# First stage by halves of the tokens: chained scans over 1024 columns, elementwise work on VectorE

### What is the reference?

```
ek = exp(min(side, 30)); ekv = ek * side; euk = exp(min(u + side, 30))      # per channel decay[m, batch]
num = fwd_scan(ekv) + bwd_scan(ekv) - ekv + euk * side
den = fwd_scan(ek)  + bwd_scan(ek)  - ek  + euk
cond = sigmoid(x) * (0.8 + 0.2 sigmoid(sum(cond_512)))[batch] * num / max(den, 1e-8)         # module m = 0, 1
xh = cond0 @ W_in + b;  gate_x, gate_a = sigmoid(block_diag(xh))
mag = exp(-8 gate_a softplus(a));  angle = a_imag * gate_a
h_t = mag_t * exp(i angle_t) * h_(t-1) + sqrt(1 - mag^2) * gate_x * xh      # complex, 128 channels
x1 = x + [re h, im h] @ W_out + b
```

### What does the change do?

All token arrays are laid out as halves of 512 tokens (two batches) with both channel chunks inside, so that a half is 1024 adjacent columns. For each module, half and source VectorE runs one forward scan over 1024 columns, with a decay array (`chains`) that is zero at each start of a batch; ScalarE multiplies the result by 1 - decay^2, except at each batch's last column; VectorE runs one backward scan over it in place. That gives forward + backward - own value, so the joining operation goes. GpSimd fills zeros and constants only, and its former elementwise work of this stage goes to VectorE. The maximum with 1e-8 goes to ScalarE, as a Relu with biases. The recurrence too runs by halves, between the scans of the modules, and the two dummy runs of matmuls ahead of its products are 12 and 20 long for each half. Instead of the last ratio, the weight loads wait for `cond1`.

```diff
-WARM = {"x_h": 18, "lru_out": 26, "qkv": 13, "pv2": 7, "pv3": 8, "head1": 13, "tiles1": 8, "fold1": 33}
+WARM = {"x_h": 12, "lru_out": 20, "qkv": 13, "pv2": 7, "pv3": 8, "head1": 13, "tiles1": 8, "fold1": 33}
 SLICES = KC * B
+CHAINS = ((0, 0), (1, 0), (0, 1), (1, 1))
+SCALED = tuple((m, h, n) for h in range(NH) for m in range(2) for n in range(2))
+EUK = ((0, 0), (1, 0), (0, 1), (1, 1))
...
+EXP_MAX = float(np.exp(np.float32(30.0)))
...
-            for c in range(KC):
-                sp.dma_start(side[:, c], d["sideT"][:, c]).then_inc(sem(f"side_in{c}"), 16)
+            for h in range(NH):
+                sp.dma_start(side[:, h], d["sideT"][:, h]).then_inc(sem(f"side_in{h}"), 16)
...
-            sp.wait_ge(sem("ratio"), 2 * KC)
+            sp.wait_ge(sem("cond1"), NH)
...
-            for c in range(KC):
-                pool.wait_ge(sem(f"side_in{c}"), 16)
-            for c in range(KC):
-                pool.wait_ge(sem("ek"), c + 1)
-                signal(g.tensor_tensor(ekv[:, c], ek[:, c], side[:, c], ALU.mult), "ekv")
-            own_terms(0)
+            link(g.memset(resets[:], 1.0))
+            link(g.memset(resets[:, 0:HALF:S], 0.0))
+            for w in range(4):
+                last = g.memset(chains[w][:, 0:T + 1:S], 0.0)
+            signal(last, "chains_zero")
...
-            for c in range(KC):
-                newton_product(0, c)
-            for c in range(KC):
-                add_own(0, c)
-
-            own_terms(1)
-            for c in range(KC):
-                finish_denominator(c)
-            pool.wait_ge(sem("norm"), 1)
-            signal(g.tensor_tensor(gate_x, gate_x, norm, ALU.mult), "gate")
-            add_own(1, 0)
-            pool.wait_ge(sem("gated"), 1)
-            pool.wait_ge(sem("sincos"), 2)
-            signal(g.tensor_tensor(t1, xi, sn, ALU.mult), "turned")
-            add_own(1, 1)
-            for c in range(KC):
-                newton_product(1, c)
-            pool.wait_ge(sem("lru_scan"), 1)
-            for n in range(NH):
-                half = slice(n * HALF, (n + 1) * HALF)
-                signal(g.tensor_tensor(t1[:, half], xi[:, half], sn[:, half], ALU.mult), "turned_back")
-            for c in range(KC):
-                num, r = scratch[c][0], scratch[c][3]
-                signal(g.tensor_tensor(num, num, r, ALU.mult), "num_r")
```

More of the change, by code:

```diff
@@ L171, in lane @@
             return region[:, n * T:(n + 1) * T]
[L174 to L179, removed]
+        sets = [[lane(5 * m + n) for n in range(5)] for m in range(2)]
+        pair = [lane(10 + n).rearrange("p (k n) -> p k n", k=KC) for n in range(2)]
+        gates = [lane(12 + n).rearrange("p (k n) -> p k n", k=2) for n in range(2)]
+        size = lane(14).rearrange("p (k n) -> p k n", k=2)
+        chains = [region[:, 15 * T + w * (T + 1):15 * T + (w + 1) * (T + 1)] for w in range(4)]
+        at = 15 * T + 4 * (T + 1)
+        wg_bd = region[:, at:at + 512].rearrange("p (g k n) -> p g k n", g=2, k=KC)
+        assert at + 512 <= 20 * T
+        turn, angle, by_cos, by_sin = (work[:, n * T:(n + 1) * T].rearrange("p (k n) -> p k n", k=2) for n in range(4))
+        w_in = work[:, 4 * T:4 * T + 512].rearrange("p (k n) -> p k n", k=KC)
+        w_out = work[:, 4 * T + 512:5 * T].rearrange("p (k n) -> p k n", k=KC)
         gu_w = [region[:, 0:L0.experts * KC * L0.gu_cols].rearrange("p (e k n) -> p e k n", e=L0.experts, k=KC),
@@ L549, in _ @@
             pe.wait_ge(sem("tf_read"), 1)
[L550 to L554, removed]
+            def into_state(h):
+                pe.wait_ge(sem("inverse"), 2 * h + 1)
+                keep_warm(7, WARM["x_h"])
+                pe.wait_ge(sem("cond0"), h + 1)
                 for m in range(2):
                     for k in range(KC):
-                        last = mm(bank[:, 2 * n + m], w_in[:, k, m * P:(m + 1) * P], cond[:, k, toks],
-                                  start=k == 0, stop=k == KC - 1)
+                        last = mm(bank[:, 2 * h + m], w_in[:, k, m * P:(m + 1) * P], cond[:, h, k], start=k == 0, stop=k == KC - 1)
@@ L643, in split_up @@
                         last = products(bank[:, 2 * n + g], [[a[:, g, k] for a in w] for k in range(KC)],
-                                        [[a[:, k, cols] for a in c_split] for k in range(KC)], True, True)
+                                        [[a[:, n, k] for a in c_split] for k in range(KC)], True, True)
                     last.then_inc(sem(f"shared_up{l.index}"), 1)
@@ L823, in _ @@
                 for k in range(KC):
-                    last = mm(bank[:, t, 0:QKV], cond[:, k, t * P:(t + 1) * P], w_qkv[:, k], start=k == 0, stop=k == KC - 1)
+                    last = mm(bank[:, t, 0:QKV], cond[:, t // 4, k, (t % 4) * P:(t % 4 + 1) * P], w_qkv[:, k], start=k == 0, stop=k == KC - 1)
                 last.then_inc(sem("qkv_psum"), 1)
@@ L875, in _ @@
             link(fn(lru[:, 2:3], lru[:, 1:2], ACT.Exp, scale=-1.0))
-            def own_exp(m, c):
-                act.wait_ge(sem("uk"), m * KC + c + 1)
-                e = scratch[c][4]
-                signal(fn(e, e, ACT.Exp), "euk")
[L883 to L890, removed]
-                    signal(fn(r, r, ACT.Exp, scale=-1.0), "inverse")
+            signal(fn(lru[:, 3:4], lru[:, 2:3], ACT.Ln, bias=1.0), "softplus")
@@ L917, in _ @@
                 for m in range(2):
-                    last = fn((xr, xi)[m][:, n * HALF:(n + 1) * HALF], bank[:, 2 * n + m], ACT.Identity,
-                              bias=chan[:, COL_BIN + m:COL_BIN + m + 1])
+                    last = fn(pair[h][:, m], bank[:, 2 * h + m], ACT.Identity, bias=chan[:, COL_BIN + m:COL_BIN + m + 1])
                 signal(last, "xh")
-                if n == 0:
-                    for c in range(KC):
-                        own_exp(1, c)
-            warm(ACT.Sigmoid)
@@ L1063, in _ @@
                 for k in range(KC):
-                    last = fn(cond[:, k, n * HALF:(n + 1) * HALF], bank[:, 2 * k + n], ACT.Copy)
+                    last = fn(cond[:, n, k], bank[:, 2 * k + n], ACT.Copy)
                 signal(last, "attT")
-            sigmoid_x("x3")
+            for h in range(NH):
+                sigmoid_x(h, "x3")
             router_exp(L1)
@@ new lines, in backward @@
+            def backward(m, h, n):
[4 more added lines that the diff above has]
+                e = sets[m][2].rearrange("p (k n) -> p k n", k=KC)
+                if m == 0:
+                    dve.wait_ge(sem(f"side_in{h}"), 16)
+                for c in range(KC):
+                    u = chan[:, COL_U + m * KC + c:COL_U + m * KC + c + 1]
+                    last = v.tensor_scalar(e[:, c], side[:, h, c], u, 30.0, ALU.add, ALU.min)
+                signal(last, "uk")
@@ L1175, in make_cond @@
-                    signal(ins, f"cond{m}")
-            for c in range(KC):
-                denominator(0, c)
+                    signal(v.tensor_tensor(cond[:, n], cond[:, n], ratio[:, m % 2, n], ALU.mult), f"cond{m}")
+            own_exponent(0, 0)
+            key_min(0)
[6 more added lines that the diff above has]
+            numerator(0, 0)
             link(v.tensor_scalar(gain[:, 0], tf[:, 1], 0.2, 0.8, ALU.mult, ALU.add))
@@ L1180, in _ @@
             signal(v.tensor_scalar(gain[:, 1], gain[:, 0], -1.0, None, ALU.mult), "tf_read")
-            for c in range(KC):
-                link(v.tensor_copy(gains[:, c * B:(c + 1) * B], gain[:, 0]))
-            for c in range(KC):
-                numerator(0, c)
+            for b in range(B):
+                out = gains[:].rearrange("p (h c b) -> p h c b", h=NH, c=KC)[:, b // 2, :, b % 2]
+                last = v.tensor_copy(out, gain[:, 0, b:b + 1].broadcast_to((P, KC)))
+            link(last)
@@ L1194, in _ @@
-            for c in range(KC):
-                divide(0, c)
-            make_cond(0)
-            for c in range(KC):
-                own_exponent(1, c)
-            for c in range(KC):
-                denominator(1, c)
-            numerator(1, 0)
-            dve.wait_ge(sem("turns"), 1)
-            for b in range(B):
-                cols = slice(b * S, (b + 1) * S)
-                last = v.tensor_tensor_scan(t1[:, cols], ones[:, 0:1].broadcast_to((P, S)), t0[:, cols], 0.0, ALU.mult, ALU.add)
@@ L1227, in _ @@
-            signal(last, "lru_scan")
-            for n in range(NH):
-                a = slice(n * HALF, (n + 1) * HALF)
-                link(v.tensor_tensor(t0[:, a], xr[:, a], cs[:, a], ALU.mult))
-                link(v.tensor_tensor(t2[:, a], xr[:, a], sn[:, a], ALU.mult))
-                link(v.tensor_tensor(gate_x[:, a], xi[:, a], cs[:, a], ALU.mult))
-                link(v.tensor_tensor(norm[:, a], t2[:, a], gate_x[:, a], ALU.add))
-                dve.wait_ge(sem("turned_back"), n + 1)
-                signal(v.tensor_tensor(mag[:, a], t0[:, a], t1[:, a], ALU.subtract), "h")
@@ L1237, in _ @@
-            for c in range(KC):
-                divide_late(c)
-            for n in range(NH):
```

(10 more changed lines are left out.)

229 lines of the change are left out of this document (51 added, 178 removed).

### Where does the old version spend its time?

The page is one execution under the profiler, slowest core; times in us unless marked ns, Lnnn a source line. Parts: engine busy times, 40 slices in busy tenths (PEclk is TensorE's granted clock), DMA queues, the critical chain, the costliest instruction groups (busy, mean ns, idle before and its releaser), DMA issues.

```text
span 654.4 us, 7546 instructions
## 1 busy us (share of the span) xinstructions
PE 468.5 (72%) x1924; PEld 315.2 (48%) x1925; DVE 426.0 (65%) x841; ACT 186.7 (29%) x384; POOL 200.3 (31%) x207
## 2 busy tenths in 40 slices
PE   0003900508998898888888998999859995887784
PEld 0003400404644565555555665788638743655563
DVE  6999999998522689999998224234496462233333
ACT  5220464202611222222222223343531430232320
POOL 4332471750071122222222113122040035155450
PEclk9999865657799989999999999999978999699997
DMA  6950000002953233333332432475100013233205
GB/s 211 323 156 0 0 0 1 1 1 101 429 209 105 90 106 106 112 112 99 99 96 94 135 123 72 151 276 224 50 0 1 0 41 115 64 97 103 82 18 192
DMA packets 32883, 68.64 MB, mean 105 GB/s; under 512 B 5207, under 2 KB 23642, under 8 KB 31456
## 3 DMA queue, kind: packets, MB, share of 16 engines
q1 hardware_dynamic: 28736, 59.96, 27.4%
q0 software_dynamic: 4128, 8.44, 3.7%
HBM read 51.51 MB, written 19.75 MB: 109 GB/s over the span
## 4 chain that ended last, share of the span: by engine, by line
PE 40%; DVE 37%; issue 7%; DMA 5%; POOL 5%; ACT 4%; SPq 1%; DVEq 0%; POOLq 0%; ACTq 0%
PE bank L725 15%; PE bank L631 8%; PE bank L746 5%; POOL slots_dram L488 4%; DVE sh_h L1414 4%; DVE region L1116 3%; DVE sh_h L1415 3%; DVE region L1117 2%; DVE work L1117 2%; PE bank L585 2%; DVE work L1116 2%; PE bank L574 2%; DVE region L1120 2%; PE bank L734 1%; ACT work L1002 1%
## 5 line engine op out<-in xcount | busy, mean ns | idle before, releaser
L725 PE MATMUL bank<-region,work 128*128 x400 | 142.9, 500 | 12.3 <-issue 5.0
L725 PEld LDWEIGHTS bank<-region,work 128*128 128x128 f32 x400 | 74.3, 197 | 73.5 <-issue 70.1
L542 PE MATMUL bank<-ones 128*128 128x128 f32 x252 | 34.3, 302 | 93.4 <-DVE work L1120 52.1
L542 PEld LDWEIGHTS bank<-ones 128*128 128x128 f32 x252 | 33.5, 217 | 96.0 <-issue 56.3
L1356 DVE TENSOR_TENSOR work<-work,bank 128x128 f32<-128x128 f32 (+1 forms) x100 | 32.0, 345 | 67.9 <-ACT work L1009 67.5
L1009 ACT ACTIVATE work<-bank 128x128 f32<-128x128 f32 (+1 forms) x100 | 32.6, 326 | 121.4 <-PE bank L725 121.4
L499 POOL DMA_INDIRECT back_dram<-work,meta_to x54 | 57.2, 1058 | 10.2 <-POOL passed L498 8.3
L498 POOL TENSOR_TENSOR passed<-ones 128x1 f32<-128x1 f32 x54 | 12.0, 222 | 148.0 <-DVE work L1363 147.7
L488 POOL DMA_INDIRECT slots_dram<-rows,slot_i x32 | 31.0, 969 | 85.4 <-DVE slot_i L1309 76.3
L746 PE MATMUL bank<-stream,work 128*128 128x256 f32 x230 | 53.5, 380 | 0.8 <-ACT work L1015 0.8
L1015 ACT ACTIVATE work<-bank 128x128 f32<-128x128 f32 (+1 forms) x54 | 24.6, 456 | 73.8 <-PE bank L734 73.8
(11 more groups left out here) (251 smaller groups left out, 877.5 us busy)
## 6 DMA issues: line engine op xcount, KB each, us to landing
stream<-down_dram SPq DMA_DIRECT2D x23, 640.0 KB, 4.0
region<-gu_dram SPq DMA_DIRECT2D x4, 2560.0 KB, 17.6
stream<-shared_dram SPq DMA_DIRECT2D x12, 384.0 KB, 3.6
slots_dram<-blank SPq DMA_DIRECT2D x1, 4128.0 KB, 26.3
region<-slots_dram SPq DMA_DIRECT2D x32, 129.0 KB, 2.1
rows<-back_dram SPq DMA_DIRECT2D x8, 512.0 KB, 6.2
region<-gu_dram SPq DMA_DIRECT2D x1, 4096.0 KB, 14.6
slots_dram<-blank SPq DMA_DIRECT2D x1, 3096.0 KB, 12.2
```

The costliest lines, as they stand in the source:

```text
L542: mm(bank[:, bank_no, 0:P], ones[:], ones[:], start=True, stop=True)
L725: last = mm(bank[:, GU[tile.b][p], 0:2 * width], xT[:, tile.b % 3, k * P:(k + 1) * P], w[:, k, at:at + 2 * width], start=k == 0, stop=k == ...
```

### What were the times without the change?

| | |
|---|---|
| median of 3 runs | 654.24 us (652.85 to 656.25) |
| profiled execution, span | 654.4 us |
| VectorE busy | 426.0 us (65%) |
| TensorE busy | 468.5 us (72%) |
| ScalarE busy | 186.7 us (29%) |
| GpSimd busy | 200.3 us (31%) |
| chain that ended last | TensorE 40%, VectorE 37%, issue 7% |

### What was expected?

VectorE was taken to bound the first stage: first scan at about 10 us, 113 us of work, waits of 9 and some 5 us, so the head starts at about 137 us, 22 us earlier; 632 us, range 622 to 643.

### Did it help?

Change in run time: -2.9%.

The changed kernel takes 635.99 us (635.17 to 636.49, 4 runs) against 653.55 us (652.57 to 656.25, 4 runs) of the kernel before: 17.6 us less. The ratio is 0.9711 with a 95% interval of 0.9669 to 0.9752, which is 16 to 22 us. The profiled executions span 633.8 and 654.4 us; that of the kernel before was the longest of its four.

What follows compares the result with a forecast made beforehand.

Steps and rivals of the forecast that it cites:

- slow and fast forms of one instruction: First stage: the same scan takes 0.58 or 2.68 us, read as VectorE and GpSimd hindering each other; GpSimd is taken out.
- VectorE's work: First stage after the change: scans 44 us, two-operand passes 61, one-operand passes 5, small operations 3; together 113 us.
- The 49 two-operand passes: VectorE's two-operand passes over 1024 columns in the first stage: about 49 at 1.23 us, put at 61 us.
- The unit prices: VectorE, 1024 columns: a scan four times 0.58 us, a two-operand pass 1.23 us, a one-operand pass 0.69 us.
- The waits: VectorE's waiting in the first stage, on top of its work: 9 us between the halves, some 5 us at the end.
- the sigmoid that VectorE wants between the halves: After cond0's second half VectorE waits for ScalarE's sigmoid of x1's first half, behind TensorE's input product: 9 us.
- 5 us at the end: End of the first stage: output product, table load, sigmoid and last gating, some 5 us beyond VectorE's work.
- What follows the stage: Everything behind the head's start, weight loads included, shifts with it, 22 us earlier.
- the 1 to 2 us later that were forecast: Weight loads start 1 to 2 us later relative to the head, expected to be hidden.
- The way to a slower kernel: First stage: VectorE waits 4 us for ScalarE at each of 12 hand-offs, 48 us, giving about 670 us; slower 0.04.

### Why was the prediction right, and which of its terms were off?

**The main cause.** The kernel is 17.6 us faster because GpSimd no longer works beside VectorE, which bounds the first stage (all work up to the router's matmuls). In the kernel before, GpSimd's elementwise work, 23 passes over 1024 columns, held up VectorE's instructions for 45.2 us: with those passes left out and VectorE's instructions the same, VectorE was busy 103.2 us instead of 148.4 us, and the router began at 113.9 us instead of 159.4 us. Doing the passes on VectorE costs 27.1 us of its time (130.3 against 103.2 us busy). With that move alone in the old kernel, and neither long scans nor new halves, the time was 635.7 us, that of the whole change (636.0 us). And twelve GpSimd products that nothing reads, added to the changed kernel, took it back to 652.9 us. The prediction read slow and fast forms of one instruction (2.68 and 0.58 us, 3.25 and 1.23 us) as the two engines hindering each other, and that is right.

The Trainium skill, page "SBUF — State Buffer", section "Who interferes with whom", says that a VectorE instruction with two SBUF inputs contends with a GpSimd instruction that reads SBUF, over a shared read interface. The trace agrees as far as the delay goes (3.25 us for such a pass beside a GpSimd pass, 1.24 us without it); the interface itself no run here shows.

**VectorE's work.** Predicted were 113 us behind a first scan at 10 us. Measured: from the first scan at 10.4 us to the end of the stage VectorE was busy 110.9 us, 2 us less. (The 49 two-operand passes at 1.23 us are 60 us and not the 61 us of the sum.) The unit prices held: 2.29 us for a scan over 1024 columns where 2.32 was taken, 1.22 us for a two-operand pass where 1.23 was taken.

**The waits.** This is the term that was mis-sized. The forecast added 14 us: 9 us for the sigmoid that VectorE wants between the halves, 5 us at the end. From the first scan on VectorE was idle 20.6 us (131.5 us less 110.9 us busy): 11.0 us for that sigmoid, 3.3 us at the end (2.5 for the last sigmoid, 0.8 for the output product), 3.6 us at three hand-offs that the forecast did not name (1.9 for a scaling, 1.0 for the turns, 0.7 for sine and cosine), and the rest in short gaps, most of some hundredths of a microsecond. So the stage ended at 141.9 us and not at 137 us, 17.5 us sooner and not 22.

The waits of VectorE in the changed kernel up to 160 us (us in total, times, longest), whose first row is the two sigmoids:

```profile
DVE cond L1161 <- ACT cond L872: 13.5, 2, 11.0
...
DVE region L1124 <- ACT region L859: 1.9, 1, 1.9
...
DVE work L1172 <- ACT work L892: 1.0, 1, 1.0
DVE x L1206 <- PE bank L530: 0.8, 1, 0.8
DVE work L1187 <- ACT work L901: 0.7, 1, 0.7
```

**What follows the stage.** The forecast let everything behind shift with it. In the two profiled executions it shifted further: GpSimd's first scatter of rows came at 158.8 us instead of 179.4 us, 20.6 us sooner, just as their spans differ (654.4 and 633.8 us). Half of the router's small matmuls, those of the first 512 tokens, now run before the second half is gated, so 3.6 us of them stand in the chain and not 7.0 us. In the traces this gain of 3.1 us, which the forecast did not have, made up for part of the 4.9 us by which the stage ended later than forecast, so it is in part luck that the whole time lies so near the forecast 632 us. (The medians are 17.6 us apart and not 20.6 us: the profiled execution of the kernel before was the longest of its four.) The loads of the experts' weights were issued 1.6 us before the router's start in the kernel before and with it in the changed one, the 1 to 2 us later that were forecast, and the first expert matmuls still came 20.4 us sooner (207.18 and 186.78 us), so this cost nothing visible.

**The way to a slower kernel.** It asked for 4 us at each of 12 hand-offs to ScalarE. (On top of the predicted 632 us these 48 us give 680 us, in place of its 14 us of waits 666 us; 670 us was stated.) From the first scan to the router VectorE waits 17.1 us for ScalarE in all, and 11.0 us of that is one wait. So the danger was real, though smaller: the idle time took back what the new structure saved, as the next paragraph shows.

**What the structure itself brought.** The prediction did not separate it from the move. Chained scans and halves take 16.9 us of busy time off VectorE compared with the move alone (130.3 to 113.4 us), most of it the 32 joining operations, which take 13.4 us there. They also bring 19.1 us of idle time, by sending each half through VectorE, TensorE and ScalarE in turn. The net is nothing: 636.0 against 635.7 us. With the gating that has this 11.0 us wait put two operations later in the changed kernel, the stage shortens by only 1.75 us in the trace, because ScalarE's series of gates, table loads and sines is then the next limit.

### What carries over to other kernels?

When one instruction shows two durations in a trace, and the longer one exceeds the other by about as much as another engine's pass takes, look at what that engine does at that time before counting work. A helper engine pays only if its pass costs the bounding engine less than doing it would: here a GpSimd pass cost 2.0 us of VectorE's time and doing it there 1.2 us. When a change moves work and rebuilds the order at once, try the move alone: here it gave the whole gain.

### What did the runs show of the hardware that was not expected?

- The cost of a GpSimd pass to VectorE is not one number. The real work, 23 passes, cost 2.0 us for each on average; 12 products of one array with itself cost 1.5 us each (18.3 us more busy time), though each occupied GpSimd for 2.7 us. Neither is the whole duration of the pass, 2.3 to 3.3 us in the records of the real ones. Why it differs between the two kinds was not tried.
- The two real passes with a single input array, a maximum with a constant, held VectorE least: beside each, of 3.0 us, one scan of 256 columns took 1.45 us and the next ones 0.66 us, where beside a GpSimd addition one took 2.77 us. From the timeline of the kernel before:

```profile
80.49 2.77 DVE L1117 TENSOR_TENSOR_SCAN work<-decay,ek 128x256 f32<-128x256 f32 x1
...
82.80 3.03 POOL L427 TENSOR_SCALAR region<-region 128x1024 f32<-128x1024 f32 x1
83.18 1.45 DVE L1116 TENSOR_TENSOR_SCAN work<-decay,ek 128x256 f32<-128x256 f32 x1
```

- The Trainium skill, "SBUF — State Buffer", "Who interferes with whom", calls the shared pair of ports an exclusive lock and says, of VectorE's two-port modes, that whoever issues first has it for its whole instruction. The trace does not fit whole instructions exactly: the delays of 2.0 and 1.5 us are shorter than the GpSimd passes of 2.3 to 3.3 and 2.7 us, by the recorded durations.
- Even the smallest operations were held: an addition of one column (the softplus) took 2.3 us in the kernel before, beside a GpSimd pass, and 0.16 us in the changed kernel. So was one with a single input array: an addition and minimum with constants over 1024 columns took 2.89 us beside a GpSimd pass and 0.77 us without GpSimd's passes.
- A table load took 1.28 us and the activation behind it started 0.02 us later (101.60 and 102.90 us in the changed kernel). The Trainium skill, "ScalarE: Activation LUTs", "What ACT_TABLE_LOAD costs", gives 1283 ns, which agrees, and about 1380 ns more for a drain, which is not seen here: the activation ahead of the load ended at 101.59 us.
- Twenty dummy matmuls ahead of an output product (40 records, 7.06 us, ending as it starts) let it take 3.45 us instead of 6.58 us, and the router's first half 1.92 us instead of 2.75 us. With them the granted clock was 1.00 in both stretches, the upper of the two levels (2.4 GHz). Without them TensorE had been idle 28.4 us before the product, and the granted clock was 0.55 during it, mostly the lower level (1.2 GHz), and 0.66 in the router's first half. The mean of the stage was 0.77 with them and 0.73 without.
